# An attention kernel of four layers: in the second, VectorE takes negated maxima only and ScalarE exponentiates straight from the score banks

## What was changed

In the second layer VectorE reads a score tile with a plain maximum reduction, negated, that writes one value a row and no tile. ScalarE reads the scores from PSUM and writes the exponentials into the ring. The wait for a free place in the ring goes from VectorE to ScalarE, and TensorE writes a score bank again only when ScalarE's exponential has read it (`probs_ready` in place of `rows_max_ready`). The first layer is left as it was.

```diff
                 if halves[0] == 0:
                     of = layer if i >= 2 else before
-                    if of in (0, 1):
+                    if of == 0:
                         pe.wait_ge(S["rows_max_ready"], t["rows_max_ready"].value(row_tiles_done[0] - 1))
-                    elif of >= 2:
+                    elif of >= 1:
                         pe.wait_ge(S["probs_ready"], t["probs_ready"].value(n - 1))
...
-                    if layer <= 1:
+                    if layer == 1:
+
+                        act.wait_ge(S["rows_max_ready"], t["rows_max_ready"].next())
+                        if n >= RING:
+                            act.wait_ge(S["probs_used"], t["probs_used"].value(n - RING + 1))
+                        act.activation(probs[:, n % RING, :], score_ps[n % 2][:, :], ACT.Exp, bias=row_shift[:, i % RING:i % RING + 1],
+                                       accum_out=row_sum[:, i // 4 % 2, i % 4:i % 4 + 1]).then_inc(S["probs_ready"], 1)
+                    elif layer == 0:
...
                             vec.wait_ge(S["scores_ready"], t["scores_ready"].value(n + 1))
-                            if n >= RING:
-                                vec.wait_ge(S["probs_used"], t["probs_used"].value(n - RING + 1))
-                            vec.tensor_scalar(probs[:, n % RING, :], score_ps[n % 2][:, :], -SCALE[0] if layer == 0 else -1.0, None,
-                                              ALU.mult, ALU.min, accum_out=row_shift[:, i % RING:i % RING + 1]).then_inc(S["rows_max_ready"], 1)
+                            if layer == 0:
+                                if n >= RING:
+                                    vec.wait_ge(S["probs_used"], t["probs_used"].value(n - RING + 1))
+                                vec.tensor_scalar(probs[:, n % RING, :], score_ps[n % 2][:, :], -SCALE[0], None, ALU.mult, ALU.min,
+                                                  accum_out=row_shift[:, i % RING:i % RING + 1]).then_inc(S["rows_max_ready"], 1)
+                            else:
+                                if i >= RING:
+                                    vec.wait_ge(S["probs_ready"], t["probs_ready"].value(n - RING + 1))
+                                vec.tensor_reduce(row_shift[:, i % RING:i % RING + 1], score_ps[n % 2][:, :], AX.X, ALU.max,
+                                                  negate=True).then_inc(S["rows_max_ready"], 1)
```

## What the kernel has to compute

```python
def _L1_conv_ref(x, wq, bq, wk, bk, wv, bv, fc1_w, fc1_b, fc2_w, fc2_b, gate_w, gate_b):
    B, C, H, W = x.shape                      # C = 128, H = W = 32
    h = H_HEADS                               # 4
    dk = C // h
    N = H * W
    p = x.mean(axis=(2, 3))
    f = jax.nn.relu(p @ fc1_w.T + fc1_b) @ fc2_w.T + fc2_b
    x = x * jax.nn.sigmoid(f)[:, :, None, None] + x
    q = _conv1x1(x, wq, bq).reshape(B, h, dk, N).transpose(0, 1, 3, 2)
    k = _conv1x1(x, wk, bk).reshape(B, h, dk, N)
    v = _conv1x1(x, wv, bv).reshape(B, h, dk, N)
    scale = 1.0 / float(np.sqrt(dk))
    att = jax.nn.softmax(jnp.einsum('bhnd,bhdm->bhnm', q, k) * scale, axis=-1)
    o = jnp.einsum('bhdn,bhnm->bhdm', v, att).reshape(B, C, H, W)
    gate = jax.nn.sigmoid(_conv1x1(o, gate_w, gate_b))
    return o * gate + o
```

## The kernel as it stood

| what | value |
|---|---|
| time, median of 3 runs | 678.9 us |
| the profiled execution's own time | 679.23 us |
| its span on the slowest core | 677.4 us (cores from 672.3) |
| busy: TensorE matmul, VectorE, ScalarE, GpSimd | 626.3 us (92%), 505.7 (75%), 429.4 (63%), 85.9 (13%) |
| chain that ended last | TensorE 72%, VectorE 16%, issue 6%, ScalarE 4% |
| score tiles read by VectorE's pass (layers 0 and 1) | 80 on a core, 23.7 to 264.4 us |

### Its profile

How to read it: one execution, slowest core, us unless ns; L and a number is a source line. 1 busy time by engine, 2 the same in 40 slices (tenths; PEclk the granted TensorE clock), 3 DMA queues, 4 the chain that set the end, 5 groups by cost and what they waited for, 6 DMA issues and landing times.

```text
span 677.4 us, 15411 instructions; the slowest of 8 cores (672.3 to 677.4 us)
## 1 busy us (share of the span) xinstructions
PE 626.3 (92%) x6606; PEld 250.0 (37%) x6606; DVE 505.7 (75%) x917; ACT 429.4 (63%) x552; POOL 85.9 (13%) x91
## 2 busy tenths in 40 slices
PE   4889889998899998999999999999999999899996
PEld 3445445342232232243443333333333334343322
DVE  3461555668675987679999986999886999999571
ACT  1564465687694332677777747776747776777573
POOL 3000041015050000014000301400200400003000
PEclk9999999999999999999999999999999999999999
DMA  5000044007053000016000000800000800000000
GB/s 160 0 1 1 0 94 93 0 27 161 0 119 70 2 1 1 2 33 158 2 2 5 5 1 1 189 3 2 7 3 1 188 3 2 4 5 2 2 32 32
DMA packets 13702, 24.00 MB, mean 35 GB/s; under 512 B 3108, under 2 KB 3364, under 8 KB 13506
## 3 DMA queue, kind: packets, MB, share of 16 engines
q1 hardware_dynamic: 13346, 22.94, 14.4%
q10 hardware_dynamic: 288, 0.08, 0.1%
HBM read 2.65 MB, written 1.05 MB: 5 GB/s over the span
## 4 chain that ended last, share of the span: by engine, by line
PE 72%; DVE 16%; issue 6%; ACT 4%; POOL 1%; DMA 1%; ACTq 0%; DVEq 0%; POOLq 0%
PE side_ps L491 15%; PE mix_ps L669 13%; PE score_ps L491 13%; DVE row_max L1381 7%; PE score_ps L605 5%; PE mix_ps L640 4%; PE side_ps L422 4%; DVE probs L1514 3%; PE score_ps L599 3%; PE side_ps L429 2%; PE side_ps L469 2%; PE mix_ps L658 2%; PE side_ps L658 2%; ACT probs L1220 1%; PE mix_ps L680 1%
## 5 line engine op out<-in xcount | busy, mean ns | idle before, releaser
L1381 DVE TENSOR_REDUCE row_max<-side_ps 128x1 f32<-128x512 f32 x512 | 321.0, 681 | 45.8 <-PE side_ps L491 42.5
L1220 ACT ACTIVATE probs<-score_ps 128x1024 f32<-128x1024 f32 x256 | 249.6, 1022 | 90.8 <-PE score_ps L491 90.5
L491 PE MATMUL side_ps<-k_rows,q_rows 96*32 96x512 bf16 x2048 | 201.2, 382 | 11.2 <-DVE row_max L1381 6.8
L491 PE MATMUL score_ps<-q_rows,k_rows 98*32 98x512 bf16 x2048 | 178.4, 380 | 3.1 <-ACT probs L1220 2.8
L1214 ACT ACTIVATE probs<-probs,row_shift 128x1024 f32<-128x1024 f32 x80 | 91.5, 1145 | 68.1 <-DVE probs L1514 68.0
L669 PE MATMUL mix_ps<-probs,v_pad 128*32 128x512 f32 x1024 | 132.4, 592 | 0.8 <-ACT probs L1220 0.8
L1514 DVE TENSOR_SCALAR_CACHE_REDUCE probs<-score_ps 128x1024 f32<-128x1024 f32 x80 | 96.8, 1218 | 39.6 <-PE score_ps L605 28.3
L491 PEld LDWEIGHTS side_ps<-k_rows,q_rows 96*32 96x32 bf16 x2048 | 55.0, 95 | 128.6 <-DVE row_max L1381 62.7
L491 PEld LDWEIGHTS score_ps<-q_rows,k_rows 98*32 98x32 bf16 x2048 | 55.6, 97 | 78.3 <-issue 31.5
L605 PE MATMUL score_ps<-k_rows,q_rows 96*128 96x512 bf16 x256 | 66.8, 381 | 3.2 <-DVE probs L1514 2.4
L990 POOL TENSOR_TENSOR y<-y,xn 128x512 f32<-128x512 f32 x12 | 15.3, 1276 | 203.5 <-ACT xn L1118 203.5
(11 more groups left out here) (134 smaller groups left out, 468.0 us busy)
## 6 DMA issues: line engine op xcount, KB each, us to landing
q_rows<-q_h SPq DMA_DIRECT2D x18, 256.0 KB, 3.9
k_rows<-k_h SPq DMA_DIRECT2D x18, 256.0 KB, 4.8
q_rows<-q_m SPq DMA_DIRECT2D x12, 256.0 KB, 5.5
k_rows<-k_m SPq DMA_DIRECT2D x12, 256.0 KB, 5.6
q_rows<-q_l SPq DMA_DIRECT2D x6, 256.0 KB, 4.5
k_rows<-k_l SPq DMA_DIRECT2D x6, 256.0 KB, 5.3
weights_sb<-weights SPq DMA_DIRECT2D x1, 1232.0 KB, 11.4
x_in<-x SPq DMA_DIRECT2D x2, 512.0 KB, 7.7
```

Source lines behind the costliest of these rows:

```text
L491: ins = pe.matmul(tile[cols, :], keys_or_queries[:, cols], moving, start=True, stop=True, tile_position=(0, 32 * strip))
L1220: act.activation(probs[:, n % RING, :], score_ps[n % 2][:, :], ACT.Exp, scale=SCALE[layer]).then_inc(S["probs_ready"], 1)
L1381: vec.tensor_reduce(row_max[s][:, i:i + 1], tile[:, :], AX.X, ALU.max).then_inc(S["max_taken"], 1)
```

## On the chip

Run time went up by 6.1%.

The changed kernel took 720.5 us (median) against 678.71 us beside it: a ratio of 1.0607, interval 1.0583 to 1.0631, slower by 41.8 us. The profiled execution's slowest core (core 0) has a span of 718.9 us, and its granted clock averages 0.967; on the same core the kernel before had 673.7 us at 1.000. In some runs of either kernel the cores of one die ran at a lower clock; the ratios leave such runs out, the medians don't.

The account below looks back on a forecast made before the run. TensorE, at full clock, was taken to be held by its two score banks in the second layer. 678.9 + 6.5 (first image) + 2.5 (second) + 1 (ScalarE's copies and casts) = 689 us; predicted 689.0, range 682 to 697.

Parts of the forecast that it names:

- the term for ScalarE's copies and casts: Second layer: ScalarE's copies and casts for the next image, now ahead of a bank's release, add about 1 us.
- a full clock throughout: Second layer, 64 tiles on each core: TensorE was taken to run at the full granted clock; no loss was given.
- The longer hold by itself: Score banks held for ScalarE's 1.02 us plus handover: 6.5 us over the first image's eight groups, 2.5 over the second's four.
- The crowded end of the second image: Second image's last 16 tiles: nothing lost, as scores start 1.07 us after the exponential of that bank's last tile ended.
- VectorE was to gain nothing: VectorE's score pass in the second layer: the SBUF write goes, the read of 1,024 columns stays, so no gain.
- The exponential from PSUM: ScalarE's exponential in the second layer: 1022 ns from PSUM against 1145 from SBUF, a gain where ScalarE has slack.
- The other side: VectorE's reduction 0.1 us a tile cheaper, hold hidden: crowded 16 tiles give 1.6 us, time 677 us; no separate chance.

## Afterwards

### Why the prediction was wrong

The forecast was 689 us, 10 over the kernel before, with 697 as the upper end; the time was 720.5, 41.8 over.

**The main cause.** The slowdown comes from the moment at which a score bank is given back: with TensorE's wait moved from VectorE's pass to ScalarE's exponential, and nothing else changed in the kernel before, the time was 719.65 us against 678.65, 41.0 us of the 41.8. More than half of it came back when one loop was opened. ScalarE's program had the entry work of the next turn ahead of the exponential of the tile; the projection copy in it waits for projection matmuls that TensorE issues behind the scores of the following tile; and those scores now wait for an exponential. At the full clock a tile beside a projection took 3.77 us (0.87 scores, 1.06 projection, 0.59 copy, 1.25 exponential and handover) where it had taken 1.72, and up to 4.62 where the clock had fallen. With the exponential put ahead of the entry work such tiles took 1.94 us and the kernel 697.36 us, 23.1 less. These 23.1 us hold both the loop and what the clock lost in it.

**The step that failed first: the term for ScalarE's copies and casts.** I saw that they come ahead of a bank's release, and gave them 1 us in all, as if they only added their 0.69 us now and then to a wait. They had to be traced back to what releases them. The copy waits for TensorE, and TensorE was by then waiting for ScalarE: the round covers one tile instead of two, so the second bank buys nothing. Taking that work out of the way gave back 23.1 us, the clock's share in them. ScalarE's queue is worked off in order: the exponential at 146.02 us began 0.59 us after the copy at 145.43, though the maximum that it needed had ended at 142.03. (The Trainium skill, "TensorE: Matmul & The Clock Gate", section "Architectural detail: the array is 16× 32×32, not 1× 128×128", calls the queues of ScalarE and VectorE strictly first in, first out; the trace agrees.)

**The step that failed second: a full clock throughout.** The sum took its matmul times from rows at the granted clock of 1.00. TensorE's new waits brought it down: 0.90 over turn 2 (the layer of the first image), 0.72 over the first part of turn 3 (that of the second), and 0.50, its 1.2 GHz level, from 205 to 210 us, where the scores at 207.67 had waited 1.02 us for ScalarE (all on core 0). Eight score matmuls then took up to 3.60 us instead of 2.18. (The Trainium skill, "TensorE: Matmul & The Clock Gate", section "HAM oscillation — how this bites in real kernels", has waits for DMA between bursts of matmuls bring the clock down to half; here it fell to half as well, behind waits for ScalarE of at most 1.9 us in turn 2 and 2.3 in the first part of turn 3.) Filled with dummy matmuls, the clock came back to 0.994 to 1.000 and the kernel with the exponential first gained 5.6 us more; in the changed kernel itself dummies gave 5.0 us, with the clock back in the first image's turn only. What it cost in the second image's turn shows between cores of one run of the changed kernel: 116.4 us with the clock at 0.72 over the turn's first 48.2 us, 107.9 with 0.93, 93.0 in the kernel before at 1.00.

**What held.** The longer hold by itself was put at 9 us (6.5 in the first image and 2.5 in the second), from a group of four tiles going from 6.34 to 7.4 us. With the exponential first and dummies to keep the clock up, the group took 7.9 us and the kernel 691.72 us, 12.1 over the one before. Part of that is the price of the order: with the exponential put first and the bank still given back by VectorE, the kernel took 682.28 us, and the first image's turn 70.0 us in place of 65.6. Against that kernel the hold, dummies included, shows as 4.9 us in the first image and 4.5 in the second, together 9.4. For this term the mechanism was right; the total comes near 9 by some luck, as the first image's share was put too high and the second's too low. The crowded end of the second image was to lose nothing: it took 68.7 us, and 68.8 before. VectorE was to gain nothing: 1221 ns against 1218. The exponential from PSUM was put at 1022 ns, from a form without a bias column; it took 1113, so it gained 32 ns and not 123.

**The other side.** A cheaper VectorE pass with the hold hidden (677 us) did not come about in either half.

**Left open.** How much of the 9.4 us is the hold and how much the dummies; how the 23.1 us divide between the loop at full clock and the clock that it brought down; and why the exponential first costs 4.4 us in the first image's turn where VectorE gives the banks back.

### What to carry to other kernels

When a buffer's release moves to another engine, write down that engine's instructions between the old and the new release point, and for each follow what it waits for; if one waits for work that the producer issues behind the buffer's next fill, the buffers no longer overlap, however many cycles are idle. Put the releasing instruction ahead of unrelated work in the in-order program before judging such a change, and measure what that order costs alone (here 3.6 us on the kernel before, in one run). And price TensorE's new waits together with the clock: rows at full clock understate what follows them.

### What the runs showed of the hardware

TensorE's clock fell with waits that were each short. In the quiet stretch of the changed kernel TensorE waited for ScalarE once in a group of four tiles, 1.69 us up to 176.55 and 1.70 us up to 187.10; it was busy for 11.76 of 14 us between 176 and 190 us, and its granted clock was 0.65; in the stretch from 142 to 151 us, with waits of 1.88 us and only 3.79 of 9 us busy, it was still 1.00. In the quiet stretch a group of four tiles took 10.73 us, and 7.93 us with the exponential first, dummies and the clock at 1.00; the waits for ScalarE in such a group were then 0.93 us. Whether waits and clock keep each other up isn't shown. These are the two windows of the changed kernel:

```profile
142.00:151.00 9.00, 3.79 (x12) 1.38 (x12) 2.56 (x4) 5.02 (x10) 0.40 (x1) 1.00 0.00 0
176.00:190.00 14.00, 11.76 (x39) 3.33 (x40) 6.32 (x8) 6.37 (x12) 0.80 (x2) 0.65 0.00 1
```
